# A transformer layer on one core: gate products ahead of the up products, the projection in fp16 halves, and another order in cross attention

### What is the reference?

```python
x = x + attn(layernorm(x), ...)        # 16 heads; causal latent keys, 64 selected tokens, causal window; three gates; @ w_proj
x = x + xattn(layernorm(x), ctx, ctx)  # 16 heads of 16 channels, a context of 77 tokens; @ Wo.T + bo
h = act_qdq(layernorm(x))              # act_qdq: 16-bit rounding with ONE scale, from max|.| over the whole tensor
up = act_qdq(h @ w_up.T)               # 256 -> 768, weights rounded to 4 bits in blocks of 32
gate = act_qdq(h @ w_gate.T)
sig = round_u16(sigmoid(gate))
gate = act_qdq(gate * sig)
o = act_qdq(gate * up)
x = x + o @ w_down.T                   # 768 -> 256
```

### Which lines change?

Feed-forward: TensorE makes all gate products first. Their global maximum and scale follow; the up products are made while ScalarE, GpSimd and VectorE work on the sigmoids, and the maximum of up is taken with that of the gate products. The fp16 halves of h, made once, are stored to a new scratch tensor and loaded again for the up products. A PSUM bank now holds two 256-column pieces of one kind, so one ScalarE instruction copies 512 columns where two copied 256 each. All loops of this stage are unrolled. Down stage and output product do the same work as before.

Self attention: the projection's weights and the transposed heads are kept in halves. ScalarE writes the upper half of the transposed heads, VectorE subtracts for the lower one (four instructions of 128x256 a row), and the projection is 24 fp16 matmuls a row; its result is scaled back in the residual addition. The two parts of the projection's weights are halved at the end of the first row's preparation.

Cross attention: in a period, TensorE makes the next row's first scores and the query ahead of the transposes of the heads, and the last transposes ahead of the output; ScalarE and VectorE follow that order, and the row statistics of row c+2 (on ScalarE, GpSimd and VectorE) go ahead of those of row c-2.

```diff
@@ self_attention
-        w_proj = sb("w_proj", [P, GROUPS, C])
+        w_proj = halved("w_proj", [P, GROUPS, C])
-        OT = sb("OT", [P, GROUPS, T])
+        OT = halved("OT", [P, GROUPS, T])
...
+        for n, room in ((0, "PH"), (1, "PT")):
+            flat_ = [t[:, 2 * n:2 * n + 2, :].rearrange("p a b -> p (a b)") for t in w_proj]
+            to_halve.append(("w_proj_%d" % n, flat_, rooms[room][:, taken[room]:taken[room] + 2 * C]))
...
             def projection(r):
                 bank = step_bank(r, "proj")
-                s_oT.wait_ge(pe, r, GROUPS)
+                s_oTl.wait_ge(pe, r, GROUPS)
                 for i in range(TT):
                     for g in range(GROUPS):
-                        m = pe.matmul(bank[:, i * C:(i + 1) * C], OT[:, g, i * P:(i + 1) * P], w_proj[:, g, :],
-                                      start=(g == 0), stop=(g == GROUPS - 1))
+                        m = product(bank[:, i * C:(i + 1) * C], cut(OT, ALL, g, slice(i * P, (i + 1) * P)),
+                                    cut(w_proj, ALL, g, ALL), start=(g == 0), stop=(g == GROUPS - 1))
                 m.then_inc(s_proj.sem, 1)
...
-                    copy(OT[:, g, :], bank[:, 0:T], s_oT)
+                    copy(OT[0][:, g, :], bank[:, 0:T], s_oT)
...
-                    dve.tensor_tensor(xres[:, :, :].rearrange("p a b -> p (a b)"), bank,
-                                      xres[:, :, :].rearrange("p a b -> p (a b)"), ALU.add).then_inc(s_x1.sem, 1)
+                    dve.scalar_tensor_tensor(xres[:, :, :].rearrange("p a b -> p (a b)"), bank, 1.0 / WSCALE,
+                                             xres[:, :, :].rearrange("p a b -> p (a b)"), ALU.mult, ALU.add)\
+                        .then_inc(s_x1.sem, 1)
+                elif isinstance(step, str) and step.startswith("heads"):
+                    g = int(step[5:])
+                    s_oT.wait_ge(dve, r, g + 1)
+                    dve.tensor_tensor(OT[1][:, g, :], bank[:, 0:T], OT[0][:, g, :], ALU.subtract)\
+                        .then_inc(s_oTl.sem, 1)
@@ cross_attention
-        ORDER = [("V", 0), ("K", 2), ("PV0", -1), ("PV1", -1), ("xT", 2), ("OT", -1), ("q", 2), ("y", -1), ("hT", -2)]
+        ORDER = [("V", 0), ("K", 2), ("PV0", -1), ("PV1", -1), ("xT", 2), ("q", 2), ("OT", -1), ("hT", -2), ("y", -1)]
@@ cross_attention, TensorE, one period
                 if n is not None:
                     transposes(n, 0)
-                if p is not None:
-                    heads_transposes(p)
                 if 0 <= c + 1 < B:
                     scores(c + 1, 0)
                 if n is not None:
                     queries(n)
                 if p is not None:
-                    output(p)
+                    heads_transposes(p)
                 if q is not None:
                     transposes(q, 1)
+                if p is not None:
+                    output(p)
             periods(pe, period)
@@ cross_attention, ScalarE, one period
+                if n is not None:
+                    norm(n, 0)
                 if q is not None:
                     norm(q, 1)
                 if n is not None:
-                    norm(n, 0)
                     context_upper(n)
                 if cur is not None:
                     exps(cur, 1)
...
                     transposed_rows(n, 0)
                 if cur is not None:
                     uppers(cur, 1)
+                if n is not None:
+                    query(n)
                 if p is not None:
                     heads_rows(p)
-                if n is not None:
-                    query(n)
                 if c in (-2, -1):
                     weight_upper(c + 2)
                 if c == B:
@@ feed_forward
+        UNITS = 2 * B
+        RING4 = 4
         HB = IT * T // 2
-        BODIES = 2 * B // UNITS
+        ROW_BANKS = IT // 2
+        RING_BANKS = 6
+        STAGE_BANKS = B * ROW_BANKS
@@ feed_forward, DMA queue
+            def store_halves(r):
+                s_hl.wait_ge(sp, r, 1)
+                sp.dma_start(hq_dram[bass.ds(r, 1)].rearrange("o p c -> p (o c)"),
+                             hq2[:, r % 2, :, :].rearrange("p n c -> p (n c)")).then_inc(s_hst[r % 2].sem, 16)
+            def load_halves(r):
+                s_hst[r % 2].wait_ge(sp, B // 2, 0)
+                s_ps.wait_ge(sp, 0, nth_bank(0, B - 1, 0) if r == 0 else nth_bank(1, r - 1, 0))
+                sp.dma_start(hq2[:, r % 2, :, :].rearrange("p n c -> p (n c)"),
+                             hq_dram[bass.ds(r, 1)].rearrange("o p c -> p (o c)")).then_inc(s_h2[r % 2].sem, 16)
+            def store_u(r):
+                s_cp.wait_ge(sp, 0, nth_bank(1, r + 1, 0))
+                sp.dma_start(u_dram[bass.ds(r, 1)].rearrange("o p c -> p (o c)"), ubuf[:, r % 2, :])\
+                    .then_inc(s_ust[r % 2].sem, 16)
@@ feed_forward, TensorE (what was there is in the listing above)
+            def gate_or_up(w, r):
+                for k in range(ROW_BANKS):
+                    n = nth_bank(w, r, k)
+                    s_mx.wait_ge(pe, n, 1 - RING_BANKS)
+                    for e in range(2):
+                        for c in range(CT):
+                            m = product(bank(n)[:, e * T:(e + 1) * T], [t[:, (2 * k + e) * CT + c, :] for t in wT[w]],
+                                        [hq2[:, r % 2, half, c * T:(c + 1) * T] for half in range(2)],
+                                        start=(c == 0), stop=(c == CT - 1))
+                    m.then_inc(s_ps.sem, 1)
+            for r in range(B):
+                s_hl.wait_ge(pe, r, 1)
+                gate_or_up(0, r)
+            for r in range(B):
+                s_h2[r % 2].wait_ge(pe, r // 2 + 1, 0)
+                gate_or_up(1, r)
@@ feed_forward, ScalarE (quantise_h, quantise_gate and sigmoid do the same work as before, one unit a call)
+            def copy_gate(r, k):
+                n = nth_bank(0, r, k)
+                s_ps.wait_ge(act, n, 1)
+                act.activation(G[:, r, 2 * k * T:2 * (k + 1) * T], bank(n), ACT.Copy, scale=1.0 / WSCALE)\
+                    .then_inc(s_cp.sem, 1)
+            def copy_up(r, k):
+                n = nth_bank(1, r, k)
+                if k == 0:
+                    s_ust[r % 2].wait_ge(act, r // 2, 0)
+                s_ps.wait_ge(act, n, 1)
+                act.activation(ubuf[:, r % 2, 2 * k * T:2 * (k + 1) * T], bank(n), ACT.Copy, scale=1.0 / WSCALE)\
+                    .then_inc(s_cp.sem, 1)
...
+            quantise_h(0)
+            for r in range(B):
+                if r + 1 < B:
+                    quantise_h(r + 1)
+                for k in range(ROW_BANKS):
+                    copy_gate(r, k)
+            act.wait_ge(s_zero.sem, 1)
             act.activation(spare[:, :], spare[:, :], ACT.Sigmoid)
+            for k in range(ROW_BANKS):
+                copy_up(0, k)
+            act.wait_ge(s_sc.sem, SCALED[GATE])
+            quantise_gate(0)
+            for r in range(B):
+                if r + 1 < B:
+                    copy_up(r + 1, 0)
+                quantise_gate(2 * r + 1)
+                sigmoid(2 * r)
+                if r + 1 < B:
+                    copy_up(r + 1, 1)
+                    quantise_gate(2 * r + 2)
+                sigmoid(2 * r + 1)
+                if r + 1 < B:
+                    copy_up(r + 1, 2)
+            act.wait_ge(s_sc.sem, SCALED[PROD])
@@ feed_forward, VectorE
+            def largest_of_bank(w, r, k):
+                n = nth_bank(w, r, k)
+                s_cp.wait_ge(dve, n, 1)
+                dve.tensor_reduce(am[:, n:n + 1], bank(n), AX.X, ALU.max, apply_absolute_value=True)\
+                    .then_inc(s_mx.sem, 1)
+            halve_h(0)
+            for r in range(B):
+                if r + 1 < B:
+                    halve_h(r + 1)
+                for k in range(ROW_BANKS):
+                    largest_of_bank(0, r, k)
+            s_mx.wait_ge(dve, 0, STAGE_BANKS)
+            dve.tensor_reduce(top[:, GATE:GATE + 1], am[:, 0:STAGE_BANKS], AX.X, ALU.max).then_inc(s_top.sem, 1)
+            for k in range(ROW_BANKS):
+                largest_of_bank(1, 0, k)
+            dve.wait_ge(s_tot.sem, 2)
+            scales(GATE, sc[:, INP:INP + 1], 1.0 / WSCALE)
...
+            for r in range(B):
+                if r + 1 < B:
+                    largest_of_bank(1, r + 1, 0)
+                gate_product(2 * r)
+                if r:
+                    largest(2 * r - 1, s_gp, ab, s_gpm)
+                if r + 1 < B:
+                    largest_of_bank(1, r + 1, 1)
+                gate_product(2 * r + 1)
+                largest(2 * r, s_gp, ab, s_gpm)
+                if r + 1 < B:
+                    largest_of_bank(1, r + 1, 2)
+            largest(UNITS - 1, s_gp, ab, s_gpm)
+            s_mx.wait_ge(dve, 0, 2 * STAGE_BANKS)
+            dve.tensor_reduce(top[:, UP:UP + 1], am[:, STAGE_BANKS:2 * STAGE_BANKS], AX.X, ALU.max)\
                 .then_inc(s_top.sem, 1)
```

(178 more changed lines are left out.)

259 lines of the change are left out of this document (84 added, 175 removed).

### What does the profiler show before the change?

How to read it: one execution, slowest core, us unless ns; L and a number is a source line. 1 busy time by engine, 2 the same in 40 slices (tenths; PEclk the granted TensorE clock), 3 DMA queues, 4 the chain that set the end, 5 groups by cost and what they waited for, 6 DMA issues and landing times. The chain is left out here.

```text
span 1884.7 us, 48050 instructions
## 1 busy us (share of the span) xinstructions
PE 1575.2 (84%) x17454; PEld 1208.3 (64%) x17454; DVE 1373.2 (73%) x3320; ACT 1304.4 (69%) x3250; POOL 944.8 (50%) x711
## 2 busy tenths in 40 slices
PE   3899999999999999999999999657888859950049
PEld 2567677677677677677777776446777638840038
DVE  4778778777778778777777777457778646669876
ACT  3677877877877878778778778527788625568443
POOL 0456656666656666566666566425666410014620
PEclk8999999999999999999999999768999869975569
DMA  4498988998988989899888989837666623320434
GB/s 176 103 197 179 186 190 171 196 188 177 188 183 182 193 182 185 187 184 183 186 183 181 195 175 186 166 111 144 148 147 152 128 76 135 134 106 0 167 122 123
DMA packets 636625, 301.28 MB, mean 160 GB/s; under 512 B 579968, under 2 KB 593280, under 8 KB 636032
## 3 DMA queue, kind: packets, MB, share of 16 engines
q1 hardware_dynamic: 636416, 298.51, 71.3%
HBM read 46.49 MB, written 29.36 MB: 40 GB/s over the span
## 5 line engine op out<-in xcount | busy, mean ns | idle before, releaser
L890 POOL TENSOR_TENSOR PH<-Pr,PH 128x896 f16<-128x896 f32 x256 | 483.6, 1889 | 115.7 <-ACT PH L713 115.7
L816 ACT ACTIVATE Pr<-ps,nmax 128x256 f32<-128x256 f32 (+2 forms) x1536 | 453.0, 403 | 113.7 <-DVE nmax L1077 113.1
L646 PE MATMUL ps<-QK 96*128 96x512 f32 (+2 forms) x1536 | 497.0, 440 | 3.5 <-ACT Pr L816 2.2
L871 POOL TENSOR_TENSOR st<-rot 128x512 f32<-128x512 f32 (+1 forms) x208 | 212.0, 1019 | 366.8 <-DVE rot L1000 366.8
L646 PEld LDWEIGHTS ps<-QK 96*128 96x128 f32 x1536 | 213.6, 192 | 96.7 <-issue 86.1
L713 ACT ACTIVATE PH<-Pr 128x896 f16<-128x896 f32 x256 | 243.2, 950 | 27.9 <-DMA PT<-PH 13.0
L1073 DVE TENSOR_REDUCE nmax<-ps 128x2 f32<-128x512 f32 x256 | 174.8, 683 | 62.5 <-PE ps L646 62.5
L674 PE MATMUL ps<-V_upper,PT 128*128 128x33 f16 x2048 | 168.5, 178 | 16.2 <-DMA PT<-PH 16.0
L674 PEld LDWEIGHTS ps<-V_upper,PT 128*128 128x128 f16 x2048 | 162.1, 97 | 24.7 <-issue 19.7
L2105 PE MATMUL ps<-wdT_upper,oq_upper 128*128 128x256 f16 x192 | 53.4, 278 | 142.3 <-DVE oq_lower L2299 142.3
L677 PE MATMUL ps<-V_upper,PT 128*128 128x33 f16 x2048 | 168.3, 178 | 0.0
(11 more groups left out here) (299 smaller groups left out, 4613.2 us busy)
## 6 DMA issues: line engine op xcount, KB each, us to landing
QK<-st SPq DMA_DIRECT2D x768, 104.0 KB, 2.2
u_scratch<-ubuf SPq DMA_DIRECT2D x16, 768.0 KB, 3.5
ubuf<-u_scratch SPq DMA_DIRECT2D x16, 768.0 KB, 4.2
PT<-PH SPq DMA_TRANSPOSE x288, 4.0
xin<-in_x SPq DMA_DIRECT2D x16, 256.0 KB, 3.6
x_residual<-in_x SPq DMA_DIRECT2D x16, 256.0 KB, 3.5
x_scratch<-x_residual SPq DMA_DIRECT2D x16, 256.0 KB, 2.8
x<-x_scratch SPq DMA_DIRECT2D x16, 256.0 KB, 2.9
```

Of the source, the lines that this page charges most:

```text
L646: return pe.matmul(out, left, right, start=start, stop=stop, skip_group_check=True)
L816: m = act.activation(out, src, ACT.Exp, bias=nmax[:, h % 2, c:c + 1])
L871: pool.tensor_tensor(out, first, second, ALU.add).then_inc(s_rot.sem, 1)
L890: pool.tensor_tensor(both[:, 1, :], Pr[:, h % 2, :], both[:, 0, :], ALU.subtract)\
```

### How long did it take before?

| | before |
|---|---|
| median of three runs | 1888.22 us |
| profiled execution, its own time | 1886.46 us |
| its span in the profile | 1884.7 us |
| TensorE matmul busy | 1575.2 us (84%) |
| VectorE busy | 1373.2 us (73%) |
| ScalarE busy | 1304.4 us (69%) |
| GpSimd busy | 944.8 us (50%) |
| mean granted TensorE clock | 0.922 |

### What was expected?

TensorE was taken to bound feed-forward's products and self attention, VectorE the sigmoids, and waits for normalised heads to delay cross attention's TensorE. 1888 - 31 - 9 - 9, with some 3 us given back, made 1842 us, range 1820 to 1870.

### What happened to the run time?

The kernel now needs 1.3% less time.

The changed kernel takes 1861.62 us (median of four runs, 1856.74 to 1875.25), against 1888.13 us before (1886.83 to 1892.94). The ratio is 0.9874, with a 95% interval of 0.9853 to 0.9896: 26.5 us less, where 46 us less had been forecast.

A forecast was written before the change was run, and what follows sets the result against it.

The forecast's parts named there:

- Feed-forward: 31 us less was forecast: Feed-forward: half the 1,152 matmuls move under the sigmoids; 124 + 55 = 179 us becomes 62 + 86 = 148 us.
- 45 added reductions: Feed-forward's second stage: VectorE also gets 45 bank reductions, about 0.6 us apart, 27 us, making 55 + 27 = 82 us.
- the coupling of the engines: Feed-forward's second stage: 4 us added for coupling and for two scales in a row, giving 86 us.
- the seams: Whole kernel: some 3 us given back at the seams, added to the forecast sum.
- Self attention: 9 us less was forecast: Self attention's projection: 3.4 us of fp32 matmuls a row becomes 2.6 us of fp16; 13 us over sixteen rows, 9 kept.
- the discount: Self attention: four added subtractions a row on VectorE eat a third of the projection's 13 us.
- the slow case: Self attention: VectorE stands at 64 head subtractions for ScalarE's copies, delaying score maxima; 77 us, 1910 us total; slower 0.04.
- Cross attention: 9 us less was forecast: Cross attention: scores and query fill perhaps half of TensorE's 11.1 us wait in 8 rows; 9 us less over 16 rows.

### Why was the prediction right on the direction and too high on the gain?

**The outcome.** The change made the kernel 26.5 us faster (1888.13 to 1861.62 us, ratio 0.9874). Feed-forward gives about 32 us: with its change alone the kernel took 1858.38 us against 1890.03. The new projection adds between 1 and 10 us. The new order in cross attention takes about 14 us back, and this is the main cause of the small gain: with cross attention alone put back the kernel took 1848.01 us. Most of that loss is TensorE's clock, which falls in every period of the new order (10.9 us of the kernel's time come back when the two waits ahead of the fall are filled with matmuls). The forecast was 1842 us, in a range of 1820 to 1870; the time lies in the range, the way was right, and the gain is little more than half of the forecast one.

**Feed-forward: 31 us less was forecast, 32 came.** The argument was that TensorE bounds the product stage and VectorE the sigmoid stage, so that half of the products can hide under the sigmoids for the price of VectorE's bank reductions. The first stage fell by 61.5 us (62 forecast) and the sigmoid stage grew by 27.7 us (31 forecast). VectorE's own work grew by 26.1 us, where its 45 added reductions had been priced at 27. The part that was over-priced was the coupling of the engines, at 4 us: VectorE's idle time in that stage grew by 1.6 us, from 7.7 to 9.3. A few microseconds more at the seams were also added to the sum, and of them about 2 us came: from the maximum of the gate products to the maximum of the output products it is 70.2 us now and was 68.1 us.

**Self attention: 9 us less was forecast, 1 to 10 came.** The step was TensorE's own time, 3.4 us of fp32 matmuls a row against 2.6 us of fp16 ones, less a third for the new subtractions on VectorE. Undisturbed rows are as long as that says, 71.3 us where they were 72.1 us. The spacing of the fp32 matmuls, worked out as 214 ns, is 216 ns in the trace, and the projection of a row takes 2.78 us where it took 3.62. But many rows of the changed kernel are longer, 71.5 to 73.6 us, and in the profiled execution the sum over the stage is 2.7 us; over five kernels with this code it is 4.4 us in the mean. The reason given for the discount was wrong: VectorE stands 59 us in 64 waits for ScalarE's copies, much as the slow case of the prediction had it, and yet with those subtractions and waits taken out (cross attention in its old order in both) the kernel took 1849.70 us against 1848.01 with them, and an undisturbed row 71.3 us in both. VectorE has room there. What lengthens the other rows was not settled: in one row of 73.1 us TensorE waited 1.0 us for the transposed probabilities' DMA, and in one of 73.6 us the granted clock was 0.98.

**Cross attention: 9 us less was forecast, about 14 us more came. This is the step that failed.** The prediction saw one wait, 11.1 us in 8 rows or 1.4 us a row ahead of the transposes of the heads, and took it that scores and query would fill half of it. (Half of it over 16 rows is 11 us; the 9 us stood there without a reason for the rest.) It did not ask what scores and query themselves wait for. In the old order they come late enough: ScalarE has copied the transposed x at 1447.2 us and the query starts at 1447.7 us, behind transposes and scores. In the new order the scores stand 0.94 us for VectorE's shift of the last scores, and the query stands 1.15 us for a copy that ScalarE makes only behind the second exponentials, although its input has been ready for 2 us. One wait of 1.14 us, with a shorter one ahead of it, has become three, of 0.94, 1.15 and 0.6 us. By themselves they make a period 0.8 us longer (15.38 us against 14.54 us, both at the full clock). For the other part the prediction had no term: behind two waits close together the granted clock fell to 0.53, nearly all of the time at 1.2 GHz, and the query took 3.59 us in the place of 1.99 us. The period is 17.06 us all along the steady part. Before, it was 14.5 us in most rows and 16.1 to 16.2 us in the others, in which the clock had already fallen.

Both parts are shown by runs. With about 1 us of idle matmuls put into each of the two waits, the period fell from 17.06 to 15.38 us and the kernel from 1861.62 to 1850.76 us: that is the clock's part. With ScalarE's copy moved ahead of the exponentials, the query's wait and the slow query are both gone, the period is 14.3 us, shorter than any steady one before, and the kernel took 1836.01 us. Once the copy that the query needs goes ahead too, the new order is 12 us faster than the old one by the medians (1848.01 to 1836.01). That is near the 9 us forecast, but only in part for the reason forecast: the period at the full clock is 0.3 us shorter, some 5 us over 16 rows, and about 6 us more come from the four steady periods in which the old order had lost the clock and this one does not.

**The slow case.** The strongest way to be slower had been named as VectorE standing at the head subtractions for 77 us. It stood 59 us, and an undisturbed row was no longer for it. (The 1910 us named for this case is not what its terms give: 1842 and 77 are 1919.) The real danger was in another stage.

### What carries over to other kernels?

When a step is moved into a wait of a bound engine, list what the moved step itself waits for, on every other engine and in their order; a step that comes earlier needs its producers earlier too. Here the new order cost 14 us until one ScalarE copy had moved ahead with the query, and then gave 12 us against the old order. Look also at the granted clock of each period: a new wait can cost more than its own length when the matmuls behind it run slower. When one engine is full in one stage and another in the next, moving work between them is worth the time of the first less what it adds to the second's own instructions, and that sum, taken from the spacing of instructions in full stretches, was right within 4 us in each of its two stages and within 1 us for feed-forward as a whole.

### What did the runs show of the hardware?

- The granted clock fell in the steady periods of cross attention after the change, behind two waits of TensorE, 0.94 and 1.15 us, with 0.8 us of matmuls between them (0.53 over the 3.5 us behind them). It did not fall in a steady period with one wait of 0.94 us and one of 0.6 to 0.7 us some 4.3 us later. Before the change it had fallen in part of the periods, which took 16.1 to 16.2 us in the place of 14.5, after waits of 0.66 and 1.14 us; in another period with waits of 0.67 and 1.14 us it stayed at 1.00. So the lengths of two waits do not settle by themselves whether the clock falls; what else decides it, these runs leave open.
- Matmuls that nobody uses, 8 instructions of 128x128 in fp32 in each of the two waits (about 1 us a wait), kept the clock at 1.00 and shortened the period by 1.7 us. Twice as many kept it near 1.00 too, but took nearly twice the room of the waits, and the period was 16.8 us.
- VectorE stood 59 us in self attention at waits in its own row of instructions, with no effect on its undisturbed rows: from 300 to 1100 us it is busy 81% (649 of 800 us) and TensorE 97%, and a row took 71.3 us with those waits and without them.
